# A decoder layer on one core: a variance moved two steps later, a mean folded into its subtraction, and values moved among the first steps

## The diff under test

- `head_sum` is split: the sum of squares stays after the last step of block 3 (n == 2, u == 7), and the variance and its signal move to the second step of the narrow block (n == 3, u == 1).
- The operation that turned a sum into a mean is gone from the layer norms of tokens and of heads; the subtraction is now one `scalar_tensor_tensor`, sum * (-1/D) + x.
- PE projects the values of the last sequence after the scores of step 1, and DVE adds their bias after the maxima of step 1. The context products move behind the last q and k projections, to psT instead of psS; ACT copies them after the last keys. The waits for these copies move to step 2.
- POOL starts its first queries once the four first roots are refined and the first queries are there, instead of when all four scalings are done.
- For the third sequence (b == 2) two pieces of the head transposes move one step earlier. A normalised-token buffer moves to another part of `prob`.

```diff
-        xn_first = [xnT[:], prob_flat[:, 0:S]]
+        xn_first = [xnT[:], prob_flat[:, 6 * S:7 * S]]
...
-                    **({(0, 6): [(b - 2, 4)], (1, 1): [(b - 2, 5)], (1, 2): [(b - 2, 6)], (1, 3): [(b - 2, 7)]}
-                       if b > 1 else {})}.get((n, u), [])
+                    **({(0, 6): [(b - 2, 4)], (1, 0 if b == 2 else 1): [(b - 2, 5)], (1, 1 if b == 2 else 2): [(b - 2, 6)],
+                        (1, 3): [(b - 2, 7)]} if b > 1 else {})}.get((n, u), [])
...
-            pool.wait_ge(ln_done, B)
+            pool.wait_ge(ln_roots, B)
+            pool.wait_ge(qT_ready, 1 + ONE)
             build_queries(0, True)
...
             project_k(2)
             copy_first(3)
+            project_k(3)
             act.wait_ge(c_kv, 1)
-            nc.scalar.activation(ctx_k[:], psS[0:M, 2, :], ACT.Copy).then_inc(ctx_k_copied, 1)
-            nc.scalar.activation(ctx_v[:], psS[0:M, 3, :], ACT.Copy).then_inc(ctx_v_copied, 1)
-            project_k(3)
+            nc.scalar.activation(ctx_k[:], psT[0:M, 0, :], ACT.Copy).then_inc(ctx_k_copied, 1)
+            nc.scalar.activation(ctx_v[:], psT[0:M, 1, :], ACT.Copy).then_inc(ctx_v_copied, 1)
...
-            def ln_mean(b):
+            def ln_total(b):
 
                 xt = X[:, bass.ds(b * TB, TB), :]
                 c.link(v.reduce_sum(stat[:, 0, 0:TB], xt, AX_X))
-                c.link(v.tensor_scalar(stat[:, 4, 0:TB], stat[:, 0, 0:TB], 1.0 / D, None, ALU.mult))
 
             def ln_subtract(b):
 
                 xt = X[:, bass.ds(b * TB, TB), :]
-                c.link(v.tensor_tensor(xc[:], xt, stat[:, 4, 0:TB].unsqueeze(2).to_broadcast([128, TB, D]),
-                                       ALU.subtract))
+                c.link(v.scalar_tensor_tensor(out=xc[:], in0=stat[:, 0, 0:TB].unsqueeze(2).to_broadcast([128, TB, D]),
+                                              scalar=-1.0 / D, in1=xt, op0=ALU.mult, op1=ALU.add))
...
-            def head_mean(src, st, groups):
+            def head_total(src, st, groups):
 
                 c.link(v.reduce_sum(st[:, 0, 0:groups], heads(src), AX_X))
-                c.link(v.tensor_scalar(st[:, 4, 0:groups], st[:, 0, 0:groups], 1.0 / HD, None, ALU.mult))
 
             def head_subtract(src, xc_, st, parts, groups):
 
-                mean = st[:, 4, 0:groups].unsqueeze(2).to_broadcast([parts, groups, HD])
-                c.link(v.tensor_tensor(heads(xc_), heads(src), mean, ALU.subtract))
+                total = st[:, 0, 0:groups].unsqueeze(2).to_broadcast([parts, groups, HD])
+                c.link(v.scalar_tensor_tensor(out=heads(xc_), in0=total, scalar=-1.0 / HD, in1=heads(src),
+                                              op0=ALU.mult, op1=ALU.add))
...
                 c.link(v.reduce_sum(st[:, 1, 0:groups], heads(sq_), AX_X))
+                head_variance(st, groups)
+
+            def head_variance(st, groups):
+
                 c.link(v.tensor_scalar(st[:, 2, 0:groups], st[:, 1, 0:groups], 1.0 / HD, EPS, ALU.mult, ALU.add))
                 dve.sem_inc(hn_var, 1)
...
                 refine(stat_first[b], TB, b)
+                dve.sem_inc(ln_roots, 1)
...
             project_q(3)
-            project_v(3)
             c.done()
...
                     maxima(s)
+                    if s == 1:
+                        project_v(B - 1)
                     if s >= 2:
                         copy_units(s - 2)
...
                 if f >= 0 and n == 2 and u == 7:
-                    head_sum(sq_flat, stat, TB * H)
+                    c.link(v.reduce_sum(stat[:, 1, 0:TB * H], heads(sq_flat), AX_X))
+                if f >= 0 and n == 3 and u == 1:
+
+                    head_variance(stat, TB * H)
...
             project_v(2)
+            project_qk(3)
             pe.wait_ge(c_copied, 1)
             pe.wait_ge(b_loaded, 16)
             for b in range(B):
-                mm(psS[0:M, 2, b * D:b * D + D], ctxT[:, b * M:b * M + M], cb["xwk"], start=True, stop=True)
+                mm(psT[0:M, 0, b * D:b * D + D], ctxT[:, b * M:b * M + M], cb["xwk"], start=True, stop=True)
             for b in range(B):
-                ins = mm(psS[0:M, 3, b * D:b * D + D], ctxT[:, b * M:b * M + M], cb["xwv"], start=True, stop=True)
+                ins = mm(psT[0:M, 1, b * D:b * D + D], ctxT[:, b * M:b * M + M], cb["xwv"], start=True, stop=True)
             ins.then_inc(c_kv, 1)
-            project_qk(3)
-            project_v(3)
...
-            pe.wait_ge(ctx_k_copied, 1)
-            pe.wait_ge(ctx_v_copied, 1)
...
                     scores(s)
+                    if s == 1:
+                        project_v(B - 1)
+                    if s == 2:
+
+                        pe.wait_ge(ctx_k_copied, 1)
+                        pe.wait_ge(ctx_v_copied, 1)
                     if s >= 2:
                         transpose_weights(s - 2)
```

More of the change, by code:

```diff
@@ L176, in build @@
         vec_step = sem("vec_step")
-        ln_sums, ln_means, ln_squares = sem("ln_sums"), sem("ln_means"), sem("ln_squares")
+        ln_sums, ln_means, ln_squares, ln_roots = sem("ln_sums"), sem("ln_means"), sem("ln_squares"), sem("ln_roots")
         ln_var = sem("ln_var")
@@ L899, in seed_by_bits @@
                 c.link(v.tensor_scalar(guess, guess, -1, ROOT_BITS, ALU.mult, ALU.add))
-            def ln_mean(b):
+            def ln_total(b):
                 xt = X[:, bass.ds(b * TB, TB), :]
                 c.link(v.reduce_sum(stat[:, 0, 0:TB], xt, AX_X))
-                c.link(v.tensor_scalar(stat[:, 4, 0:TB], stat[:, 0, 0:TB], 1.0 / D, None, ALU.mult))
             def ln_subtract(b):
                 xt = X[:, bass.ds(b * TB, TB), :]
-                c.link(v.tensor_tensor(xc[:], xt, stat[:, 4, 0:TB].unsqueeze(2).to_broadcast([128, TB, D]),
-                                       ALU.subtract))
+                c.link(v.scalar_tensor_tensor(out=xc[:], in0=stat[:, 0, 0:TB].unsqueeze(2).to_broadcast([128, TB, D]),
+                                              scalar=-1.0 / D, in1=xt, op0=ALU.mult, op1=ALU.add))
             def ln_centre(b):
-                ln_mean(b)
+                ln_total(b)
                 ln_subtract(b)
@@ L951, in head_centre @@
             def head_centre(src, xc_, sq_, st, parts, groups):
-                head_mean(src, st, groups)
+                head_total(src, st, groups)
                 head_subtract(src, xc_, st, parts, groups)
@@ L1167, in _ @@
                     dve.wait_ge(y_added, (f + 1) * TB + ONE)
-                    ln_mean(f)
+                    ln_total(f)
                 if f >= 0 and n == 1 and u == 1:
@@ L1179, in _ @@
                     dve.wait_ge(piece_read, piece_at(f, 3) + 1)
-                    head_mean(stage_flat, stat, TB * H)
+                    head_total(stage_flat, stat, TB * H)
                 if f >= 0 and n == 2 and u == 5:
@@ L1302, in _ @@
             x_max_half(1, 5)
-            ln_mean(B - 1)
+            ln_total(B - 1)
             ln_subtract(B - 1)
@@ L1394, in _ @@
                         dve.wait_ge(x_added, B)
-                        ln_mean(3)
+                        ln_total(3)
                     if b == 1 and i == 3:
```

## What the kernel has to compute

```python
x = x + attn(layernorm(x))            # 16 heads of 8; logits = (q k + q rel[clip(j-i)]) * 8**-0.5, causal
x = x + xattn(layernorm(x), ctx)
x = x + ffn(layernorm(x))             # top 2 of 8 experts, squared relu

def layernorm(x, eps=1e-5):
    m = mean(x, -1); v = var(x, -1)
    return (x - m) / sqrt(v + eps)

def xattn(x1, x2):
    q = head_norm(split(x1 @ Wq.T)); k = head_norm(split(x2 @ Wk.T)); v = split(x2 @ Wv.T)
    return softmax(q @ k.T) @ v @ Wp.T + bp      # head_norm: layer norm over 8 channels, gain and bias
```

## The kernel as it stood

| what | value |
|---|---|
| median of 3 runs | 480.23 us (479.43 to 480.69) |
| the profiled execution, own time | 476.53 us |
| its span | 474.7 us |
| mean granted clock of TensorE | 0.986 |
| PE busy | 436.1 us (92%) x7304 |
| DVE busy | 328.7 us (69%) x672 |
| ACT busy | 267.0 us (56%) x815 |
| POOL busy | 161.7 us (34%) x95 |
| chain that ended last, by engine | PE 69%, DVE 17%, ACT 4%, issue 4%, DMA 3%, SPq 2%, POOL 1% |

### Profiler output for the unedited kernel

One profiled execution on the slowest core, in us unless ns is written; L12 is line 12 of the kernel. 1 busy time (PEld: TensorE's weight loads), 2 busy tenths in 40 slices (PEclk: granted clock), 3 DMA queues, 4 the chain that ended last, 5 costly groups with the idle time before them and its releaser, 6 DMA issues.

```text
span 474.7 us, 17238 instructions
## 1 busy us (share of the span) xinstructions
PE 436.1 (92%) x7304; PEld 276.5 (58%) x7304; DVE 328.7 (69%) x672; ACT 267.0 (56%) x815; POOL 161.7 (34%) x95
## 2 busy tenths in 40 slices
PE   1989999999998999999799999998878989999996
PEld 1655655756654756655565665574435434767765
DVE  4747886568878478877757986867676696566633
ACT  5547466566566466555435645645543556746653
POOL 6389482224423835240951340093300000000000
PEclk9999999999999899999799999999998999999999
DMA  8131000100000000000000000000000004412351
GB/s 275 70 117 28 27 8 19 28 23 19 12 23 3 25 26 11 18 25 3 23 4 25 4 3 3 1 5 1 1 1 1 1 0 179 169 33 80 123 184 40
DMA packets 17465, 19.49 MB, mean 41 GB/s; under 512 B 1659, under 2 KB 14575, under 8 KB 17263
## 3 DMA queue, kind: packets, MB, share of 16 engines
q1 hardware_dynamic: 17391, 18.41, 11.7%
HBM read 16.17 MB, written 2.16 MB: 39 GB/s over the span
## 4 chain that ended last, share of the span: by engine, by line
PE 69%; DVE 17%; ACT 4%; issue 4%; DMA 3%; SPq 2%; POOL 1%; DVEq 0%; ACTq 0%; POOLq 0%
PE psT L1545 15%; PE psS L1516 13%; PE psS L1526 8%; PE psOM L1483 7%; PE psT L1915 5%; PE psS L1898 5%; DVE neg_max L1127 2%; DVE x_max L1110 2%; ACT prob L710 2%; PE psOM L1626 2%; PE psT L1626 2%; DVE pt_even L1091 2%; PE psS L1745 2%; PE psOM L1772 1%; PE psOM L1573 1%
## 5 line engine op out<-in xcount | busy, mean ns | idle before, releaser
L710 ACT ACTIVATE prob<-psS,neg_max 128x208 f32<-128x208 f32 (+23 forms) x256 | 120.9, 480 | 70.6 <-DVE neg_max L1127 39.7
L1127 DVE TENSOR_REDUCE neg_max<-psS 128x2 f32<-128x672 f32 (+9 forms) x96 | 77.0, 802 | 42.6 <-PE psS L1526 41.9
L475 POOL TENSOR_TENSOR stat<-stat,pack_a_sb 128x4 f32<-128x4 f32 (+2 forms) x16 | 54.2, 3390 | 152.2 <-DVE stat L930 112.9
L1545 PE MATMUL psT<-pack_a_sb,prob 128*128 128x128 f32 (+4 forms) x640 | 96.0, 286 | 6.6 <-DVE pt_even L1091 3.7
L1545 PEld LDWEIGHTS psT<-pack_a_sb,prob 128*128 128x128 f32 (+4 forms) x640 | 65.9, 133 | 45.8 <-issue 27.0
L1516 PE MATMUL psS<-k_v,q_both 64*32 64x336 f32 (+23 forms) x2048 | 88.8, 402 | 2.6 <-ACT prob L710 1.7
L1526 PE MATMUL psS<-rel_shifted,q_both 36*32 36x268 f32 (+16 forms) x2048 | 72.4, 339 | 0.0
L509 POOL TENSOR_TENSOR q_both<-qT,pack_a_sb 128x1024 f32<-128x1024 f32 x16 | 31.7, 1982 | 80.5 <-PE psS L1526 78.4
L1526 PEld LDWEIGHTS psS<-rel_shifted,q_both 36*32 36x32 f32 x2048 | 37.9, 109 | 24.5 <-issue 17.5
L710 ACT ACTIVATION_READ_ACCUMULATOR prob<-psS,neg_max 128x1 f32 x256 | 50.9, 199 | 0.0
L1091 DVE COPY pt_even<-psT 128x512 f32<-128x512 f32 x64 | 43.7, 682 | 2.9 <-PE psT L1545 2.7
(11 more groups left out here) (180 smaller groups left out, 600.5 us busy)
## 6 DMA issues: line engine op xcount, KB each, us to landing
q_rep<-q_scratch SPq DMA_DIRECT2D x128, 32.0 KB
k_v<-w_scratch SPq DMA_DIRECT2D x8, 512.0 KB, 5.5
q_both<-w_scratch SPq DMA_DIRECT2D x8, 512.0 KB, 5.4
pack_b_sb<-pack_b_dram SPq DMA_DIRECT2D x1, 1641.5 KB, 9.4
X<-x_dram SPq DMA_DIRECT2D x4, 256.0 KB, 5.4
q_scratch<-qT SPq DMA_DIRECT2D x4, 256.0 KB, 2.2
out_dram<-X SPq DMA_DIRECT2D x4, 256.0 KB, 2.9
pack_a_sb<-pack_a_dram SPq DMA_DIRECT2D x1, 535.0 KB, 4.7
```

Source lines behind the costliest of these rows:

```text
L475: nc.gpsimd.tensor_tensor(st[:, 5, 0:groups], st[:, 2, 0:groups], ca["root"][0:parts, 0:groups], ALU.pow).then_inc(seeded, 1)
L710: ins = nc.scalar.activation(prob[:, s % 4, half, 0:wide], psS[:, bank + half, at:at + wide], ACT.Exp, bias=neg_max[:, s % 4, half:half + ...
L1127: v.tensor_reduce(neg_max[:, s % 4], psS[:, bank:bank + 2, 0:read_width(*divmod(s, BS))], AX_X, ALU.max, negate=True).then_inc(max_ready, 1)
L1545: ins = nc.tensor.transpose(psT[0:w, k % 2, at:at + T], prob[:, s % 4, half, j * T:j * T + w], ident)
```

## Measured

New time over old: 0.9833, so faster.

The kernel after takes 470.88 us (median of 4 runs, 469.49 to 471.62), beside 479.83 us for the kernel before in the same comparison: a ratio of 0.9833, 95% interval 0.9803 to 0.9863. That is 8.95 us less by the medians and 8.0 us by the ratio. Its profiled execution took 471.62 us and its span is 469.8 us. That of the kernel before, 476.53 us, was faster than all four of its timed runs here, so the two traces differ by 4.9 us only.

What follows compares the result with a forecast made beforehand. PE, busy 92% of the span, was taken to wait for VectorE around each sequence's narrow block. Terms 3.4 + 1.5 + 0.3 = 5.2 us off 480.2 gave 475.0 us, range 472.3 to 478.8.

Steps and rivals of the forecast that it cites:

- The wait behind the variance: Start of two narrow blocks: variance falls from 1.92 to 0.20 us, both delays on the path, 3.4 us off.
- The folded mean: Layer norms of tokens and heads: 13 small operations go, about 3 us, half on the path, 1.5 us off.
- The fused subtraction: Layer norms on VectorE: a two-step operation on the same 512 elements, expected to have the same duration.
- In the first stage I expect nothing: First stage: no gain or loss, since PE's first scores waited for POOL's q_both, held 2.22 us by an untouched transfer.
- the last values fit PE's gap: First stage: the last values fit the gap where PE waits for the first exponentials.
- The slower end: Scalings and fused subtraction stall, late values delay POOL's second queries: 13 stalls of 0.7 us, near 484 us; slower 0.04.
- Moving two head pieces earlier: Head transposes moved a step earlier: a few tenths, entered as 0.3 us off.

## Afterwards

### Why the prediction was right in direction and too small

The main cause of the measured outcome: the heads' variance on VectorE was held for 1.92 us instead of 0.20 us at the start of two narrow blocks, because POOL was in a multiply of 2.54 us; TensorE ran dry for 2.3 and 1.9 us, and then worked on at 1.2 GHz. Moving the variance two steps later, and nothing else, took the kernel from 478.9 to 471.0 us (ratio 0.9836, 0.9800 to 0.9873); putting it back in the kernel after gave 481.0 us. The whole change gave 470.9 us against a forecast of 475.0 us and a range that ended at 472.3 us.

- **The wait behind the variance, priced at 2 x 1.7 = 3.4 us: the mechanism was right and the term was too small.** Alone, moving the variance brought 7.9 us. The step that failed is the one that counted only VectorE's lost time and took it that TensorE loses as much; what TensorE's clock does behind the wait had no term. The trace before had the rest in it: mean granted clocks of 0.92 and 0.84 over the 21 and 22 us around the two waits, stretches at 1.2 GHz that begin when PE has just been idle. They are worth at most 5.2 us of clock time. With PE kept busy through the waits by 28 extra transposes, and VectorE held 1.9 us as ever, the clock of both stretches stayed at 2.4 GHz and the kernel took 475.0 us beside 478.9 us (ratio 0.9900, 0.9864 to 0.9936). So 4.0 to 4.8 us were the clock's, by medians or ratio, and the other 3.1 to 3.9 us agree with the 3.4 us forecast for the wait itself. The Trainium skill, in "TensorE: Matmul & The Clock Gate", section "What's actually happening", says that the throttled state is the default and activity releases it. The traces agree: with PE active through the waits the mean granted clock of the two stretches was 1.00, where it had been 0.92 and 0.84.
- **The folded mean, priced at 1.5 us because half of 3 us would lie on the path: the size is borne out on coarse evidence, the half is not.** With the fold alone the kernel took 478.1 beside 478.9 us, by the ratio 1.6 us less with an interval from 0.4 to 2.8 us. But the three small operations that turned a sum into a mean while POOL held VectorE were all on the path: where each had stood, the next output multiply comes 0.83 to 0.94 us earlier in every kernel with the fold, 2.7 us in all. In the trace of the fold alone the clock behind the two waits fell further (0.84 and 0.77), and the span ended 1.8 us later than the one before, so that the forecast's 1.5 us came out near by luck as much as by its reason. Where the wait is gone too, the fold keeps its gain in the traces: with both and the old first stage the last block came 9.2 us early, with the variance moved alone 6.4 us. The fused subtraction costs the same as expected (686 for 687 ns).
- **"In the first stage I expect nothing": wrong; by the traces it costs about 2 us.** The kernel after reaches the first output multiply 2.5 us late, and with the first stage as before 0.05 us late; the times, 469.2 us for that kernel and 470.9 us for the kernel after, differ the same way, though their intervals overlap. The forecast looked at PE, and there it held: the last values fit PE's gap, and the scores behind them were no later than the first scores, which came 1.0 us late (29.22 for 28.26 us). Of that, 0.5 us also shows between kernels with the same first stage. What it left out is POOL's order. POOL's second queries wait for the last values, so they began 4.9 us later, its next jobs moved with them, and one of its multiplies of 2.55 us came to lie beside a spread on VectorE, which took 2.81 us for 0.42 us and put 1.5 us on the path.
- **The slower end (scalings held beside POOL, the fused subtraction held, POOL's second queries held up by the late values):** two of its three parts came true, the four scalings took 2.73 us for 1.12 us and the second queries came late. The fused subtraction was never held, and the sum was far from outweighing the gain. With POOL's first wait put back the scalings were short again and the time did not change, 470.9 us: they cost nothing that four runs can show.
- **Moving two head pieces earlier, a few tenths:** nothing to be seen. Over the block where they lie the kernel with the mean folded alone gained 0.94 us on the kernel before, and the kernel after with only the variance put back, which has both the fold and the moved pieces, 0.88 us.

The parts add up within what their intervals, 1.2 to 2.3 us to either side, leave open: 7.9 + 1.6 - 1.7 = 7.8 us, for 8.95 us by the medians and 8.0 us by the ratio. A part of the moved variance's gain is given back at once. With the narrow block shorter, POOL's power -0.5, one operation of 10.5 us, ends later against the steps, and its next multiply holds the spread behind the block for longer: 2.29 us in the kernel after and 1.44 us with the variance moved alone, for 0.43 us before.

### What to carry to other kernels

Where one engine's short operation shows a mean far over its smallest time, look for the engine beside it that ends at the same moment: moving the operation by a step or two can cost nothing and free all of it. Price a wait that leaves TensorE dry by the granted clock of the stretch behind it too, not only by its length; here the clock about doubled the price. And when work is moved on one engine, follow the queue of every engine whose semaphore it feeds: a job that was in nobody's way may come to lie beside one that it blocks.

### What the runs showed of the hardware that was not expected

- Held, not slowed: the DVE operations beside POOL's multiply end with it. The spread of the kernel after began at 48.63 and ended at 51.44 us, where POOL's multiply ended at 51.17 us, 0.27 us before; the variance before ended at 229.11 us and the multiply at 229.05 us. It struck operations on a single SBUF tensor (variance, mean, scalings) and one on two (spread). Beside the same kind of multiply the sum of squares, a reduction out of SBUF, kept its 0.68 us, a bias addition out of PSUM its 0.69 us, and row maxima out of PSUM went on as usual. The Trainium skill, "SBUF — State Buffer", section "Who interferes with whom", says that a GpSimd instruction that reads SBUF and a VectorE instruction with two SBUF inputs exclude each other for a whole instruction, and GpSimd and a VectorE instruction in a two-port mode likewise. The rows agree for the spread, and for the variance they show the hold, though not the mode.
- The clock can fall behind short idle stretches: in the kernel before PE's longest single wait there was 2.3 us at the first of the two narrow blocks and 1.9 us at the second, and 0.08 x 21 = 1.7 us and 0.16 x 22 = 3.5 us of clock time were lost behind them. Behind waits of the same lengths the mean was 0.92 and 0.77 in the kernel after with the variance put back in its old place.
